# A retrieval layer's scatter in two 64-row halves of the PE array, its gather evicted by ScalarE, its index selection re-laid

### What is the reference?

```python
h = silu(x @ W_up.T + b_up) @ W_down.T + b_down          # [t, 128]
q = (h @ W_q.T) as 2 sides x 8 heads x 64
sim = q . keys                                           # 45 keys a side and head
(sx, ix), (sy, iy) = top_k(sim, 8)                       # each side
sc, pk = top_k((sx[..., :, None] + sy[..., None, :]).flatten(), 8)
indices = (ix[:, None] * 45 + iy[None, :]).flatten()[pk] # 64 experts a token, of 2048
z = silu((h . down_embed[indices]) * softmax(sc))
out = sum_k z[k] * up_embed[indices[k]]                  # [t, 256]
x = x + tanh(g_ffn) * out
```

### Which lines change?

The scatter's matmul of a pair (128 rows, 32 columns) becomes two of 64 rows and 16 columns, one for each token of the pair, which write to a bank each; `pick_hi` and `wt_hi` are half as wide, the scatter goes in two halves instead of four quarters, and ScalarE evicts each half with two activations of 512 columns. The gather's quarters are evicted by ScalarE (`take_z`) to `z_got`, and VectorE multiplies and sums that in SBUF. In the choice of experts the arrays `one_hot`, `chosen`, `top_f` and `side_i` change their order, so that the sum over the 8 candidates reads neighbours; three small activations (`numbers`) become one, and two small products (`probabilities`) one. On ScalarE, tanh comes ahead of the silu of the up layer. The semaphores' counts follow.

```diff
-        top_f = sb("top_f", [P, K, 2 * NH], bf16)
+        top_f = sb("top_f", [P, 2 * NH, K], bf16)
...
-        pick2f = sb("pick2f", [P, 2 * HK], bf16)
-        one_hot = area5[:, 512:1024].bitcast(bf16).rearrange("p (a k) -> p a k", a=K)
-        chosen = sb("chosen", [P, K, 2 * HK], bf16)
-        side_i = sb("side_i", [P, K, 2, NH])
+        pick2f = sb("pick2f", [P, 2 * HK, 2], bf16)
+        one_hot = area5[:, 512:1024].bitcast(bf16).rearrange("p (x a) -> p x a", a=K)
+        chosen = sb("chosen", [P, 2 * HK, K], bf16)
+        side_i = sb("side_i", [P, 2, HK])
...
-        pick_hi = sb("pick_hi", [P, PAIRS, 2 * EC], bf16)
+        pick_hi = sb("pick_hi", [P, PAIRS, EC], bf16)
...
-        z_sel = area2[:, 3072:4096].rearrange("p (j c) -> p j c", c=EC)
+        z_got = area2[:, 3072:4096].rearrange("p (j c) -> p j c", c=EC)
...
-        wt_hi = sb("wt_hi", [P, 3, PAIRS, 2 * EC], bf16)
+        wt_hi = sb("wt_hi", [P, 3, PAIRS, EC], bf16)
...
-        scatter_bank = lambda t: (0, 1, 3, 0) if at(t, B - 2) else (5, 6, 7, 5)
+        scatter_bank = lambda t: ((0, 1), (3, 0)) if at(t, B - 2) else ((5, 6), (7, 5))
...
-            def take_wt(t, q):
+            def take_z(t, q):
+
+                act.wait_ge(s("z_got_ps"), 4 * t + q + 1)
                 if q == 0:
+                    reuse(act, "act_in_ready", t)
+                for side in range(2):
+                    rows = slice(side * PAIRS, (side + 1) * PAIRS)
+                    last = act.activation(z_got[rows, q * QP:(q + 1) * QP, :],
+                                          bank[gather_bank(t)[q]].rearrange("p (j s c) -> p j s c", s=2, c=EC)[rows, :, side, :], ACT.Copy)
+                last.then_inc(s("z_got_ready"), 1)
+
+            def take_wt(t, half):
+                if half == 0:
                     reuse(act, "out_ps", t)
-                act.wait_ge(s("wt_e_ps"), 4 * t + q + 1)
+                act.wait_ge(s("wt_e_ps"), 2 * (t + 1) if half else 2 * t + 1)
                 for side in range(2):
-                    act.activation(
-                        wt_e[:, :, side * PAIRS + q * QP:side * PAIRS + (q + 1) * QP].rearrange("p c j -> p j c"),
-                        bank[scatter_bank(t)[q]].rearrange("p (j s c) -> p j s c", s=2, c=EC)[:, :, side, :],
-                        ACT.Copy).then_inc(s("wt_e_ready"), 1)
+                    first = side * PAIRS + half * HP
+                    act.activation(wt_e[:, :, first:first + HP], bank[scatter_bank(t)[half][side]].rearrange("p (j c) -> p c j", c=EC),
+                                   ACT.Copy).then_inc(s("wt_e_ready"), 1)
 
             def numbers(t):
 
                 act.wait_ge(s("part_ready"), t + 1)
                 reuse(act, "by_k_ps", t)
-                act.activation(by_token[:, 0, :, :], part_u[:, 0:1, :].broadcast_to([P, 2, HK]), ACT.Copy)
-                act.activation(by_token[:, 1, 0, :], part_u[:, 1, :], ACT.Copy)
-                act.activation(by_token[:, 1, 1, :], part_u[:, 1, :], ACT.Copy, bias=float(EC)).then_inc(s("numbers_ready"), 1)
+                act.activation(by_token[:, 0:2, :, :], part_u[:, :, :].unsqueeze(2).broadcast_to([P, 2, 2, HK]), ACT.Copy).then_inc(s("numbers_ready"), 1)
 
             def experts(t):
+                if there(t):
...
+                if there(t):
+                    tanh_act(t)
                 if there(t + 2):
                     silu_up(t + 2, 0)
-                if there(t):
-                    tanh_act(t)
-                if there(t + 2):
                     silu_up(t + 2, 1)
...
                 if at(t, B - 2):
                     for part, q in ((1, 2), (1, 3), (2, 2), (2, 3)):
                         part_z(B - 1, part, q)
+                    for q in range(4):
+                        take_z(B - 1, q)
                 if there(t):
                     take_wt(t, 0)
-                    take_wt(t, 1)
                 if there(t + 1) and not at(t, B - 2):
                     part_z(t + 1, 1, 2)
                     part_z(t + 1, 1, 3)
                 if there(t):
-                    take_wt(t, 2)
-                    take_wt(t, 3)
+                    take_wt(t, 1)
                 if there(t + 1) and not at(t, B - 2):
                     part_z(t + 1, 2, 2)
                     part_z(t + 1, 2, 3)
                 if there(t + 2):
                     exp_best(t + 2)
+                if there(t + 1) and not at(t, B - 2):
+                    for q in range(4):
+                        take_z(t + 1, q)
+                if there(t + 2):
                     numbers(t + 2)
...
-                link(dve.tensor_copy(pick2f[:, :].rearrange("p (k s h) -> p k s h", s=2, h=NH), pick2[:, :, :].rearrange("p s (h k) -> p k s h", k=K)))
-                link(dve.tensor_tensor(one_hot[:, :, :], iota8[:, :, :], pick2f[:, :].unsqueeze(1).broadcast_to([P, K, 2 * HK]), ALU.is_equal))
+                link(dve.tensor_copy(pick2f[:, :, :], pick2[:, :, :].rearrange("p s k -> p (s k)").unsqueeze(2).broadcast_to([P, 2 * HK, 2])))
+                link(dve.tensor_tensor(one_hot[:, :, :].rearrange("p x (r i) -> p x r i", i=2),
+                                       iota_row[:, 0:K].rearrange("p (r i) -> p r i", i=2).unsqueeze(1).broadcast_to([P, 2 * HK, K // 2, 2]),
+                                       pick2f[:, :, :].unsqueeze(2).broadcast_to([P, 2 * HK, K // 2, 2]), ALU.is_equal))
...
-                link(dve.tensor_tensor(chosen[:, :, :].rearrange("p a (k g) -> p a k g", k=K), one_hot[:, :, :].rearrange("p a (k g) -> p a k g", k=K),
-                                       top_f[:, :, :].unsqueeze(2).broadcast_to([P, K, K, 2 * NH]), ALU.mult))
+                    dve.tensor_tensor(by_token[:, 2, :, :].rearrange("p s (h k) -> p s h k", k=K),
+                                      bexp[:, :, :].unsqueeze(1).broadcast_to([P, 2, NH, K]),
+                                      brec[:, :].unsqueeze(1).unsqueeze(3).broadcast_to([P, 2, NH, K]), ALU.mult).then_inc(s("by_token_ready"), 1)
+
+                link(dve.tensor_tensor(chosen[:, :, :].rearrange("p (g k) a -> p g k a", k=K), one_hot[:, :, :].rearrange("p (g k) a -> p g k a", k=K),
+                                       top_f[:, :, :].unsqueeze(2).broadcast_to([P, 2 * NH, K, K]), ALU.mult))
                 sum_exps()
-                link(dve.tensor_reduce(side_i[:, :, :, :].rearrange("p k s h -> p (k s h)"), chosen[:, :, :].rearrange("p a x -> p x a"), X, ALU.add))
+                link(dve.tensor_reduce(side_i[:, :, :].rearrange("p s x -> p (s x)"), chosen[:, :, :], X, ALU.add))
...
-                for q in range(4):
-                    dve.wait_ge(s("z_sel_ps"), 4 * t + q + 1)
-                    for side in range(2):
-                        rows = slice(side * PAIRS, (side + 1) * PAIRS)
-                        last = dve.tensor_tensor(z_sel[rows, q * QP:(q + 1) * QP, :],
-                                                 bank[gather_bank(t)[q]].rearrange("p (j s c) -> p j s c", s=2, c=EC)[rows, :, side, :],
-                                                 pick_hi[rows, q * QP:(q + 1) * QP, side * EC:(side + 1) * EC], ALU.mult)
-                    last.then_inc(s("z_sel_read"), 1)
-                dve.wait_ge(s("z_sel_read"), 4 * (t + 1))
-                link(dve.tensor_reduce(z_k[:, :], z_sel[:, :, :], X, ALU.add))
+                dve.wait_ge(s("z_got_ready"), 4 * (t + 1))
+                link(dve.tensor_tensor(z_got[:, :, :], z_got[:, :, :], pick_hi[:, :, :], ALU.mult))
+                link(dve.tensor_reduce(z_k[:, :], z_got[:, :, :], X, ALU.add))
...
-                pieces = 4 if at(t, B - 1) else 1
+                pieces = 2 if at(t, B - 1) else 1
...
-                                                 wt_part[:, part, pairs, :].unsqueeze(2).broadcast_to([P, PAIRS // pieces, EC, 2]), ALU.mult)
+                                                 wt_part[:, part, pairs, :].unsqueeze(2).broadcast_to([P, PAIRS // pieces, EC // 2, 2]), ALU.mult)
...
                     if q == 3 and not at(t, B - 1):
-                        pe.wait_ge(s("z_sel_read"), 4 * t + 1)
+                        pe.wait_ge(s("z_got_ready"), 4 * t + 1)
...
-            def scatter(t, q):
-
-                if q == 0:
+                    last.then_inc(s("z_got_ps"), 1)
+
+            def scatter(t, half):
+
+                if half == 0:
                     pe.wait_ge(s("wt_hi_ready"), t + 1)
-                    pe.wait_ge(s("z_sel_read"), 4 * (t + 1))
+                    pe.wait_ge(s("z_got_ready"), 4 * (t + 1))
                     if there(t + 1):
                         pe.wait_ge(s("z_low_ready"), 4 * t + 6)
                     if at(t, B - 2):
                         pe.wait_ge(s("top_ready"), B)
-                if at(t, B - 1):
-                    pe.wait_ge(s("wt_hi_ready"), t + 1 + q)
-                if q == 3:
-                    pe.wait_ge(s("wt_e_ready"), 8 * t + 2)
-                for j in range(QP):
-                    pair = q * QP + j
+                else:
```

(82 more changed lines are left out.)

### What does the profiler show before the change?

How to read it: one execution, slowest core, us unless ns; L and a number is a source line. 1 busy time by engine, 2 the same in 40 slices (tenths; PEclk the granted TensorE clock), 3 DMA queues, 4 the chain that set the end, 5 groups by cost and what they waited for, 6 DMA issues and landing times.

```text
span 451.3 us, 12461 instructions
## 1 busy us (share of the span) xinstructions
PE 382.2 (85%) x4780; PEld 321.8 (71%) x4780; DVE 369.8 (82%) x1222; ACT 202.1 (45%) x436; POOL 47.3 (10%) x57
## 2 busy tenths in 40 slices
PE   0867899889988987519899989989989999977996
PEld 0635677657666877319789779779879889875895
DVE  4777987886885547897999999998999999999760
ACT  1224256345344634614824924815815816606321
POOL 2542143043044000000000000000000000000000
PEclk9979989998898998659998999998998989988899
DMA  7314342000000000323005005005004013022000
GB/s 227 88 26 137 110 156 67 1 17 17 1 0 1 0 2 2 129 91 159 3 2 200 3 3 199 0 1 197 0 25 174 0 48 151 0 94 106 4 14 13
DMA packets 14659, 27.88 MB, mean 62 GB/s; under 512 B 4770, under 2 KB 12964, under 8 KB 13476
## 3 DMA queue, kind: packets, MB, share of 16 engines
q1 hardware_dynamic: 14628, 27.46, 17.3%
HBM read 26.28 MB, written 1.18 MB: 61 GB/s over the span
## 4 chain that ended last, share of the span: by engine, by line
DVE 47%; PE 27%; issue 16%; ACT 6%; DMA 1%; DVEq 1%; POOL 1%; SPq 0%; ACTq 0%; POOLq 0%
DVE top_i L765 5%; DVE wt_hi L874 5%; PE bank L1153 4%; PE wide L1124 4%; DVE side_i L805 3%; PE bank L1062 3%; DVE top_v L761 3%; DVE qk_bits L669 2%; PE bank L971 2%; DVE pick L780 2%; DVE area L849 2%; PE wide L954 2%; DVE smax L688 2%; DVE best L776 2%; DVE pick_hi L827 2%
## 5 line engine op out<-in xcount | busy, mean ns | idle before, releaser
L1153 PE MATMUL bank<-up_sb,area 128*128 128x256 f32 x256 | 59.1, 390 | 6.7 <-ACT area L552 6.7
L1153 PEld LDWEIGHTS bank<-up_sb,area 128*128 128x128 f32 x256 | 49.2, 195 | 16.5 <-issue 6.2
L1124 PE MATMUL wide<-area 128*128 128x32 bf16 x1536 | 41.3, 179 | 18.4 <-DVE area L821 9.2
L1124 PEld LDWEIGHTS wide<-area 128*128 128x128 bf16 x1536 | 40.5, 97 | 20.6 <-DVE area L821 9.7
L523 ACT ACTIVATE area<-wide 128x512 bf16<-128x512 f32 x72 | 41.0, 598 | 7.3 <-PE wide L1101 3.7
L836 DVE TENSOR_TENSOR area<-lo_hi_k,iota_row 128x2048 bf16<-128x2048 bf16 x32 | 39.0, 1218 | 0.0
L387 POOL TENSOR_TENSOR area<-area,head_mask 128x1024 f32<-128x1024 f32 x16 | 30.0, 1897 | 79.9 <-ACT area L434 79.9
L1144 PEld LDWEIGHTS wide<-wt_hi,area 128*128 128x128 bf16 x1344 | 35.2, 96 | 3.1 <-DVE wt_hi L874 0.9
L1144 PE MATMUL wide<-wt_hi,area 128*128 128x32 bf16 x1344 | 35.6, 176 | 0.9 <-DVE wt_hi L874 0.9
L442 ACT ACTIVATE area<-area 128x1024 f32<-128x1024 f32 x16 | 16.9, 1057 | 43.1 <-DVE area L692 43.1
L954 PE MATMUL wide<-area 128*128 128x512 f32 x64 | 34.7, 673 | 1.1 <-POOL area L387 0.8
(11 more groups left out here) (160 smaller groups left out, 734.4 us busy)
## 6 DMA issues: line engine op xcount, KB each, us to landing
area<-lo_scratch SPq DMA_DIRECT2D x8, 2048.0 KB, 7.2
up_sb<-up SPq DMA_DIRECT2D x1, 2048.0 KB, 9.7
x<-x SPq DMA_DIRECT2D x1, 1024.0 KB, 5.6
area<-x_t SPq DMA_DIRECT2D x8, 128.0 KB, 2.0
wup_sb<-w_up_t SPq DMA_DIRECT2D x1, 1024.0 KB, 5.0
down_sb<-down_t SPq DMA_DIRECT2D x1, 1024.0 KB, 5.0
out<-y_out SPq DMA_DIRECT2D x8, 128.0 KB, 6.7
area<-w_kv SPq DMA_DIRECT2D x1, 512.0 KB, 3.9
```

Source lines behind the costliest of these rows:

```text
L1124: last = mm(bank[gather_bank(t)[q]][:, j * 2 * EC:(j + 1) * 2 * EC].rearrange("p (s q c) -> p s q c", q=4, c=4), pick_r[:, pair, :], z_par ...
L1153: last = mm(bank[2][:, 0:D], wt_e[:, c, :], up_sb[:, c, :], start=c == 0, stop=c == EC - 1)
```

### What were the times without the change?

| | us |
|---|---|
| median of 3 runs (lowest, highest) | 454.75 (454.61, 455.01) |
| the profiled execution | 453.15 |
| its span in the trace | 451.3 |
| TensorE matmul busy | 382.2 (85%) |
| TensorE weight load busy | 321.8 (71%) |
| VectorE busy | 369.8 (82%) |
| ScalarE busy | 202.1 (45%) |
| chain that ended last, by engine | VectorE 47%, TensorE 27%, issue 16%, ScalarE 6% |

### Did it help?

Run time went up by 5.6%.

The changed kernel takes 481.44 us (480.36 to 482.34) against 454.88 us for the kernel before on the same chip: ratio 1.0555, 95% interval 1.0478 to 1.0633, slower by 26.6 us. Its profiled execution took 482.34 us, the span in the trace is 480.6 us (451.3 before).

The account below looks back on a forecast made before the run. VectorE and TensorE, both nearly full, took turns setting the expert stage's end; after the change TensorE alone would. 454.75 - 9 - 3 + 3 = about 446, a little less for a steadier TensorE: 445 us, range 434 to 470.

Parts of the forecast that it names:

- The scatter at no cost: Expert stage's scatter: twice the matmuls, but two halves on different rows run side by side, so 0 change.
- Tanh ahead of the silu: ScalarE in the expert stage: tanh moves ahead of the layer above's activation, helping VectorE keep up; no separate size given.
- The gather read by ScalarE, -9: Gather on TensorE: idle ScalarE reads the bank instead of VectorE, so the gather runs through without waiting: -9 us.
- a lighter VectorE: VectorE in the expert stage: cheaper reads and wt_hi products, 3.8 us less per tile, so TensorE alone sets the step.
- a steadier TensorE: TensorE: a little more gain, taking the sum from about 446 us to 445.
- The first steps and the last tiles, -3: First steps and last tiles of the expert stage, where VectorE leads: -3 us.
- Evictions at the end of the scatter, +3: Combine waits for two whole-bank evictions of 0.6 us after the last half: about +0.4 in each of eight tiles, +3.
- The way to slower, 486 us: Scatter: short matmuls limited by number, not rows, add 5.1 us in each of eight tiles; slower overall given 0.27.

### Why was the prediction wrong?

The forecast was 445 us (434 to 470); the changed kernel took 481.4, against 454.9 before. Two steps failed, both counted at no cost, and two small terms were off; the main gain was right.

- **The scatter at no cost: this failed, and it is the main cause.** The forecast was that two half matmuls on different rows run side by side, so that twice as many take the same time. They do: 192 halves take 2.57 us, 96 full ones took 2.56, and with both halves put on the same rows 192 took 5.0. What was left out is what the form does around itself. With the scatter alone put back to full rows (and wt_hi made for them, in six products instead of three) the kernel took 456.2 us instead of 481.4: the half matmuls cost 25 us. They cost it in two ways.
  - *The clock.* Each half streams 16 columns in the time in which a full one streamed 32. In the loop the granted clock fell from 2.4 to 1.2 GHz within the scatter, and from its second pass on the combine behind it took 8.57 to 9.07 us instead of 7.17. With 32 columns in each half matmul and all else alike, the combines of those four steps took 7.17 at 2.4 GHz and the kernel 473.8 us: 7.7 us less.
  - *The number of instructions.* Full rows against half rows of 32 columns, 456.2 against 473.8 us, leaves about 17.6 us, and it is lost where code runs for the first time. There TensorE paused within the scatters of tiles 0, 1, 6 and 7 with nothing in the profile to wait for, about 8 us in all (9 with 16 columns), and 2.8 us in a gather; the combines behind these scatters ran partly at half clock, 8.9 to 10.2 us, where full rows gave 7.2 to 8.7. From the loop's second pass on there is no such pause, and none in any scatter once its matmuls were used up at half the pace. That the pauses are instructions being brought in, and that they bring the clock down too, is the likely reading; neither was tested by itself.
- **Tanh ahead of the silu, booked as a help for VectorE: this failed too.** ScalarE ran them in the order of the program, so the up layer's silu now waits for the gather to be evicted, multiplied and summed, then for tanh and a table load of 1.28 us, and the down layer on TensorE waits for the silu: 9.4 us in all. With tanh put back between the halves of silu the wait was 0.2 us and the kernel took 468.4 us: 13.1 us less.
- **The gather read by ScalarE, -9, and a lighter VectorE: right.** The wait of 8.4 us is gone; the product in SBUF took 1.23 us (estimate 1.2), a wt_hi product 0.68 (0.69), and VectorE had 42 us less to do. With the scatter in full rows, the old place of tanh and wt_hi ready in two pieces the kernel took 444.9 us, against 454.8 for the kernel before beside it (ratio 0.980, 0.972 to 0.988). That this is the 445 of the forecast is in part luck. The up layer's matmuls, which had often run at half clock behind the gather's wait, took 20.0 us in the loop instead of 25.8, where the forecast had less than 1 us for a steadier TensorE.
- **The first steps and the last tiles, -3: not there.** Between the traces of that kernel and of the kernel before, the time up to the second gather is 0.2 us shorter, the loop 10.0 us shorter, and what follows the loop's last combine 2.9 us longer. The six products of wt_hi may have a part in that; no run separates it.
- **Evictions at the end of the scatter, +3: a little small.** With full rows and the new evictions it is 7.0 to 7.1 us from a scatter's start to its combine's in the loop, 6.6 before, and 7.1 to 7.5 for the last two tiles, 6.1 before: about +5 in all.
- **The way to slower, 486 us because short matmuls are limited by their number: near in time, wrong in kind.** That would need 26 ns for each half; they took 13.

The Trainium skill's page "TensorEngine Tiling (Array Packing)" says under Key Properties that different tiles load weights and multiply in parallel; the 13.4 ns against 26 ns on the same rows agree. Under Instruction Overhead it gives each matmul an overhead of about 60 cycles, by which one of 1 column takes as long as one of 60, and advises not to take the tiling factor from a dimension that is already small. The traces agree: 192 halves took 2.57 us with 16 columns each and with 32, so that halving the columns as well as the rows bought no time.

### What carries over to other kernels?

Before a matmul is split for the array's sake, ask what limits it: here a pair took 26 ns whole or in halves, so the split could only add instructions and thin out the work, and it was paid for in a slower clock for the matmuls behind it and in pauses where code runs for the first time: 25 us in all. When a change moves an operation ahead on an engine that works in order, follow what then stands behind it, up to the engine that sets the end. And a change of several parts is best priced part by part: two of them hid a gain of 10 us in the rest.

### What did the runs show of the hardware?

- TensorE's granted clock fell while the engine was busy nearly without a gap: within the scatter of 16-column halves it went from 1.00 to 0.50, with 32 columns it stayed at 1.00. A wait of 1.78 us for the silu in the same step left it at 1.00 for the 8 us behind it.
- With two instructions each 13 ns (a weight load and a matmul) the scatters in code that ran for the first time broke off, in pauses of 0.3 to 2.1 us; at 26 ns they did not, though tile 0's gather, also at 26 ns, still broke off once for 2.1 us. In code that the loop had run once already there was no such pause at 13 ns.
